# Label sums on TensorE, and gated residuals formed in token order with spread gates and bias products

### Which function is being tuned?

```python
x = x * select_mask(x, cond)                 # top 64 of 128 channels, per batch
# block 1: modulated attention and MLP, gates per batch and feature
sh1, sc1, g1, sh2, sc2, g2 = split(silu(cond) @ Wc + bc, 6)
y = attention(modulate(ln(x), sh1, sc1))     # 16 heads of 8
x = x + g1[:, None, :] * (y @ Wo + bo)
x = x + g2[:, None, :] * (gelu(modulate(ln(x), sh2, sc2) @ W1 + b1) @ W2 + b2)
# block 2: graph attention, two directions d, keys 0..19
self_feat = concat(x, cond or 0) @ W_self.T + b_self
for d in (0, 1):
    A = adj if d == 0 else swap(adj)
    label_bias = A @ w_bias + b_bias         # sum over the 11 labels
    aff = where(A.sum(-1) > 0, q k^T, NEG) + label_bias
    out += softmax(aff) @ ...
x = x + relu(self_feat + out)
# block 3: FiLM attention (one head) and MLP
x = x + (attn(film(rmsnorm(x))) @ proj_w + proj_b)
x = x + gelu(film(rmsnorm(x)) @ mlp_w1 + mlp_b1) @ mlp_w2 + mlp_b2
```

### What was edited?

The label sums become products. The edge tensor is laid out with (key, label) pairs on partitions, in three groups of 11, 11 and 10 keys; ScalarE casts each from int32 to float32, and TensorE multiplies them with a block matrix that holds the label weights and ones, so that label bias and edge count of all chunks stand in two PSUM quarters. VectorE forms the masked bias in two halves and transposes it once; ScalarE copies it into the layout that the softmax reads.

The gates of block 1 are computed a second time with batches on partitions, the bias is added by GpSimd, and 32 transfers spread each batch's row over its 32 token partitions. The output and down projections give token-ordered tiles directly, with the biases put into PSUM ahead by a product of ones with three bfloat16 parts of the bias. The gate is then a multiply in token order, followed by an add to `xres`; the transposes between them are gone, and so is the late bias add of GpSimd (`b2`). The loads are split and reordered, ten of the idle products are gone, and `TURNS` is another order on every engine.

```diff
...

+            sp.dma_start(w1s[:, 0:W1AT["wq"]], ...).then_inc(ld_wc, 16)
+            sp.dma_start(wblk[...], wblk_d).then_inc(ld_wblk, 16)
+            for g, n in enumerate(GROUPS):
+                sp.dma_start(adjs[g][0:NL * n, :], adjT[g, 0:NL * n, :]).then_inc(ld_adj[g], 16)
+            sp.dma_start(w3s[:, 0:W3AT["wq"]], ...).then_inc(ld_films, 16)
+            sp.dma_start(w2s[:, 0:W2AT["wsv"]], ...).then_inc(ld_wsq, 16)
...
-            sp.dma_start(adjs[:, :, :], adj.rearrange("(t p) e -> p t e", p=P)).then_inc(ld_adj, 16)
+            sp.wait_ge(gates_done, 1)
+            for b in range(B):
+                sp.dma_start(gates[S * (b % BT):S * (b % BT) + S, b // BT, :],
+                             gaten[b:b + 1, :].unsqueeze(1).to_broadcast([1, S, 2 * D])).then_inc(ld_gates, 16)
...

+            for g, n in enumerate(GROUPS):
+                act.wait_ge(ld_adj[g], 16)
+                act.activation(adjf[g][0:NL * n, :], adjs[g][0:NL * n, :], ACT.Copy).then_inc(adj_float, 1)
...
+            act.activation(gaten[:, :], a_hi[1][0:B, :], ACT.Copy).then_inc(gates_in, 1)
...
+                elif name == "edge":
+                    act.wait_ge(edge_in, 3)
+                    src = edges[S * i:S * i + S, :, :, :].rearrange("p a (g b2) s -> p a g b2 s", b2=2)
+                    for b2 in range(2):
+                        for j2 in range(2):
+                            at = S * (2 * j2 + b2)
+                            last = act.activation(edgeb[i][at:at + S, :, :, :], src[:, :, :, b2, :], ACT.Copy)
+                    last.then_inc(edge_done, 1)
...

-            def edge_bias(part, c):
+            def edge_bias(part):
+                half, r = part // 2, 2 * S * (part // 2)
+                if part in (0, 2):
+                    dve.wait_ge(edge_mm, 1)
+                    at[half]["noedge"] = step(dve.tensor_scalar(noedge[:, half, :],
+                        edge_sum[half][2 * S:P, :], 0.0, NEG, ALU.is_le, ALU.mult))
+                elif part in (1, 3):
+                    dve.scalar_tensor_tensor(out=edges[r:r + 2 * S, 1, :, :], in0=edge_sum[half][0:2 * S, :],
+                        scalar=colof("bedge")[0:2 * S, :], in1=noedge[:, half, :], op0=ALU.add, op1=ALU.add)
+                else:
+                    dve.transpose(edges[:, 0, :, :], edges[:, 1, :, :]).then_inc(edge_in, 1)
...
             def gate(m, c):
-                dve.scalar_tensor_tensor(out=xm[c], in0=b_lo[c], scalar=colof(name), in1=g,
-                                         op0=ALU.add, op1=ALU.mult).then_inc(side[c], 1)
+                if m == 0:
+                    dve.wait_ge(ld_gates, 16 * B)
+                at[c]["gated"] = step(dve.tensor_tensor(xm[c], b_lo[c],
+                    gates[:, T * c:T * c + T, D * m:D * m + D], ALU.mult))
+
+            def add_gated(c):
+                dve.wait_ge(dve_step, at[c]["gated"])
+                dve.tensor_tensor(xres[c], xm[c], xres[c], ALU.add).then_inc(x_ready[c], 1)
...

-            keep_clock(a_lo[3], 4)
...
-            keep_clock(b_lo[3], 6)
+            for g, n in enumerate(GROUPS):
+                pe.wait_ge(adj_float, g + 1)
+                for c in CH:
+                    even = S * (1 - c % 2)
+                    last = pe.matmul(edge_sum[c // 2], wblk[0:NL * n, g, even:even + P],
+                                     adjf[g][0:NL * n, CW * c:CW * c + CW],
+                                     start=(g == 0 and c % 2 == 0), stop=(g == len(GROUPS) - 1 and c % 2 == 1))
+            last.then_inc(edge_mm, 1)
...
+            def bias_rows(dst, k):
+                pe.matmul(dst.rearrange("p (t d) -> p t d", d=D), onesb[:, :],
+                          biasb[:, k, :].unsqueeze(1).to_broadcast([PARTS * B, T, D]), start=True, stop=False)
...
+            def mlp_down(m, i, c):
+                pe.wait_ge(gelu_done[c], MLP * m + max(i + 1, 2))
+                if i == 0:
+                    bias_rows(b_lo[c], m + 1)
+                for t in range(T):
+                    last = pe.matmul(b_lo[c][:, P * t:P * t + P], hid[c][:, i, P * t:P * t + P],
+                                     w("w2", i), start=False, stop=((i, t) == (MLP - 1, T - 1)))
...
                 elif name == "wo0":
-                    pe.matmul(b_lo[c], w1of("wo"), yT[c], start=True, stop=True)
+                    bias_rows(b_lo[c], 0)
+                    for t in range(T):
+                        last = pe.matmul(b_lo[c][:, P * t:P * t + P], yT[c][:, P * t:P * t + P], w1of("wo"),
+                                         start=False, stop=(t == T - 1))
-                elif name in ("res0", "res1"):
-                    turn(a_lo[c], lambda t: xm[c][:, P * t:P * t + P], c).then_inc(turned[c], 1)
...
-    "dve": "1101030212 01310203s3 02s2132010 ...
+    "dve": "sss0010121 30s1002121 3s320s0221 ...
```

More of the change, by code:

```diff
@@ L43 @@
 NL = 11
+KG = 11
+GROUPS = (KG, KG, S - 2 * KG)
 VW = R * DH + R
@@ L81 @@
             *_parts("stats3", 2), ("apply3", 0), *_parts("mod3", 2), ("res3", 0)],
-    "pool": [("rstd0", 0), *_parts("v0", 4), ("rstd1", 0), *_parts("v1", 4), *_parts("v2", 4), ("ysum", 0), ("ysum", 1), ("rstd2", 0), ("rstd3", 0), ("b2", 0)],
+    "pool": [("rstd0", 0), *_parts("v0", 4), ("rstd1", 0), *_parts("v1", 4), *_parts("v2", 4), ("ysum", 0), ("ysum", 1), ("rstd2", 0), ("rstd3", 0)],
 }
[L86 to L89, removed]
+SHARED = {"act": [("last", 0), ("films", 0), *_parts("selT", PARTS), *_parts("zero", NC), *_parts("edge", NC)],
+          "dve": [*_parts("edge", 5), ("qself", 0)],
+          "pool": [*_parts("bias", PARTS), ("bout", 0), ("bvp", 0), *_parts("flags", NC)]}
 TURNS = {
[9 rows of a table removed]
+    "pe": "0213010001 1201022321 1233300201 0330110122 3122310233 0000323010 0011101110 1100210002 2231101003 "
+            "3313221003 3313222310 2011202233 0322003322 3221103332 2003301121 0223312331 1332211110 3313322020 "
+            "0210321111 3021333022 3212000011 2311111000 3120332323 3222223233",
+    "act": "ssssss000s 1112220033 010311s012 2322313320 3000ss1110 1s01000s10 2233003111 23200s0213 0211322233 "
+            "3202020333 1012212313 2331111333 3222200011 1332232011 1000133222 332",
+    "dve": "sss0010121 30s1002121 3s320s0221 0302313011 3122230023 3103010020 2003113111 2311200323 2021132230 "
+            "3130000013 3221203000 2030121311 2202230333 0102001233 0111133323 2110212101 3132102101 3232031032 "
+            "1021031012 1310302012 1010313023 2123122323 2323323232 33220123",
+    "pool": "s01sss2s30 00011s2211 3ss3223031 230000000s 1111101120 2332321033 2033122312 3213232013 2",
 }
@@ L135, with build @@
 MEMBERS = BT * (NT - 1)
-def build(nc, x, cond, condT, adj, cols, w1, w2, w3, consts, selT_d, rows, wb, out):
+def build(nc, x, cond, condT, adjT, wblk_d, cols, w1, w2, w3, consts, selT_d, rows, brows, out):
     ctx = ExitStack()
@@ L341, in _ @@
             chain(pool.memset(half[:, :], -0.5))
+            chain(pool.memset(onesb[:, :], 1.0))
             pool.wait_ge(clip_set, 2)
@@ L348, in _ @@
             pool.wait_ge(ld_cols, 16)
[L349 to L354, removed]
+            for k, part in enumerate((0, 1, 3, 4)):
+                pool.tensor_scalar(mcol[:, k:k + 1], colof("bc", part), float(k % 2), None, ALU.add)
+            pool.tensor_copy(mcol[:, 5:6], colof("f1b", 1))
+            pool.tensor_copy(mcol[:, 7:8], colof("f2b", 1))
+            pool.tensor_scalar(mcol[:, 4:5], colof("f1b", 0), 1.0, colof("n1w"), ALU.add, ALU.mult)
+            pool.tensor_scalar(mcol[:, 6:7], colof("f2b", 0), 1.0, colof("n2w"), ALU.add, ALU.mult)\
                 .then_inc(mcol_done, 1)
@@ L364, in _, with bias_part @@
             pool.tensor_scalar(bqs[:, 3:4], colof("bq3"), D ** -0.5, None, ALU.mult).then_inc(bqs_done, 1)
+            def bias_part(k):
+                own = biasb[B * k:B * k + 1, :, :].rearrange("k m d -> k (m d)")
+                left = brow[:, :] if k == 0 else brest[:, 1, :]
+                if k == 0:
+                    pool.wait_ge(ld_brow, 32)
+                    chain(pool.memset(biasb[:, :, :], 0.0))
+                if k < PARTS - 1:
+                    chain(pool.tensor_copy(own, left))
+                    chain(pool.tensor_copy(brest[:, 0, :], own))
+                    chain(pool.tensor_tensor(brest[:, 1, :], left, brest[:, 0, :], ALU.subtract))
+                else:
+                    pool.tensor_copy(own, left).then_inc(biasb_done, 1)
+                    pool.wait_ge(biasb_done, 1)
             def inverse_root(n, c):
@@ L411, in stage @@
                     pool.wait_ge(pool_add[c], add_at["both"])
+                elif name == "bias":
+                    bias_part(i)
                 elif name == "bout":
@@ L454, in _ @@
             last.then_inc(mods_done, 1)
+            for c in CH:
+                last = act.memzero(vb[0][c][:, :, :, :, 0:R * DH])
+            last.then_inc(zeroed, 1)
             def evac_qkv(a, part, c):
@@ new lines, in edge_bias @@
+            def edge_bias(part):
```

(74 more changed lines are left out.)

212 lines of the change are left out of this document (92 added, 120 removed), and 9 rows, old and new, of the table TURNS.

### What does the profiler show before the change?

One profiled execution on the slowest core, in us unless ns is written; L12 is line 12 of the kernel. 1 busy time (PEld: TensorE's weight loads), 2 busy tenths in 40 slices (PEclk: granted clock), 3 DMA queues, 4 the chain that ended last, 5 costly groups with the idle time before them and its releaser, 6 DMA issues.

```text
span 158.2 us, 5534 instructions
## 1 busy us (share of the span) xinstructions
PE 133.6 (84%) x2190; PEld 105.1 (66%) x2190; DVE 128.0 (81%) x439; ACT 99.8 (63%) x210; POOL 79.1 (50%) x260
## 2 busy tenths in 40 slices
PE   7999589888975999997999997794699448989992
PEld 4888448666544777775878785573487337669891
DVE  0478898999999999997556947998998999699711
ACT  3593699999688948756799897671254200374340
POOL 3075325878845202483658878888854131202800
PEclk9999956999999999999999999999659985899999
DMA  4999400000000000000000000000000000000004
GB/s 139 305 404 300 177 6 2 6 0 4 4 0 4 0 0 6 0 0 4 0 6 0 4 4 4 4 2 4 6 4 2 4 0 0 0 2 4 0 0 133
DMA packets 4634, 6.11 MB, mean 39 GB/s; under 512 B 704, under 2 KB 3936, under 8 KB 4480
## 3 DMA queue, kind: packets, MB, share of 16 engines
q1 hardware_dynamic: 3872, 5.47, 10.3%
q10 hardware_dynamic: 736, 0.30, 0.7%
HBM read 5.24 MB, written 0.52 MB: 36 GB/s over the span
## 4 chain that ended last, share of the span: by engine, by line
DVE 38%; PE 33%; POOL 19%; issue 7%; ACT 1%; POOLq 0%; DVEq 0%
POOL vb L289 17%; PE bank L883 6%; PE bank L1027 5%; PE bank L942 4%; PE bank L1014 3%; DVE pr L727 3%; DVE st L644 3%; DVE mx L723 3%; PE bank L987 2%; PE bank L952 2%; DVE edgeb L590 2%; DVE y L747 2%; PE bank L944 2%; PE bank L893 2%; DVE xm L682 2%
## 5 line engine op out<-in xcount | busy, mean ns | idle before, releaser
L289 POOL COPY vb<-vS 32x64 f32<-32x64 f32 x192 | 50.3, 262 | 17.5 <-DVE vS L691 6.3
L369 POOL TENSOR_TENSOR rstd<-var,half 128x2 f32<-128x2 f32 x16 | 11.6, 725 | 40.9 <-DVE var L652 20.4
L473 ACT ACTIVATE kx<-bank,kbias,cst 128x160 f32<-128x160 f32 (+1 forms) x48 | 21.0, 531 | 0.0
L987 PE MATMUL bank<-cst,pr 128*128 128x128 f32 x96 | 16.0, 304 | 3.6 <-ACT pr L483 3.3
L483 ACT ACTIVATE pr<-pr 128x320 f32<-128x320 f32 (+1 forms) x24 | 12.0, 520 | 9.3 <-DVE pr L727 9.2
L493 ACT ACTIVATE pr<-bank,col 128x256 f32<-128x256 f32 x32 | 13.2, 475 | 5.7 <-PE bank L1014 5.7
L987 PEld LDWEIGHTS bank<-cst,pr 128*128 128x128 f32 x96 | 11.7, 154 | 6.6 <-ACT pr L483 4.4
L487 ACT ACTIVATE kx<-bank 128x512 f32<-128x512 f32 x24 | 14.0, 598 | 3.0 <-PE bank L987 3.0
L463 ACT ACTIVATE qT<-bank,bqs 128x256 f32<-128x256 f32 x16 | 7.7, 479 | 12.8 <-PE bank L944 12.7
L974 PE MATMUL bank<-kx,qT 32*32 32x80 f32 (+1 forms) x768 | 12.9, 249 | 3.1 <-issue 1.3
L974 PEld LDWEIGHTS bank<-kx,qT 32*32 32x32 f32 x768 | 9.2, 104 | 6.1 <-issue 4.7
(11 more groups left out here) (168 smaller groups left out, 327.0 us busy)
## 6 DMA issues: line engine op xcount, KB each, us to landing
adjs<-in_adj SPq DMA_DIRECT2D x1, 1408.0 KB, 11.5
w3s<-in_w SPq DMA_DIRECT2D x1, 1024.0 KB, 7.5
w1s<-in_w SPq DMA_DIRECT2D x1, 768.0 KB, 8.7
w2s<-in_w SPq DMA_DIRECT2D x1, 512.0 KB, 9.1
out<-xres SPq DMA_DIRECT2D x4, 128.0 KB, 2.0
w1s<-in_w SPq DMA_DIRECT2D x1, 384.0 KB, 5.4
xin<-in_x SPq DMA_DIRECT2D x2, 128.0 KB, 2.8
xin<-in_x ACTq DMA_DIRECT2D x2, 128.0 KB, 3.1
```

What stands on the lines that cost most here:

```text
L289: return eng.tensor_copy(vb[buf(a)][c][S * r:S * r + S, :, b4, :, DH * r:DH * r + DH], src[:, :, :, DH * r:DH * r + DH])
L369: pool.tensor_tensor(rstd[c][:, :], var[c][:, :], half[:, :], ALU.pow).then_inc(rstd_done[c], 1)
L473: last = act.activation(kx[i][c][:, :, r, 0:kn], b_hi[c][:, 0:CB * kn].rearrange("p (b k) -> p b k", k=kn), ACT.Identity, bias=kbias[:, a, ...
L987: last = pe.transpose(bank[c][i][:, P * g:P * g + P], w[c][:, i, g, :, :].rearrange("p r k -> p (r k)"), ident)
```

### How long did it take before?

| what | value |
|---|---|
| median time (lowest, highest) | 160.08 us (159.47, 161.41) |
| profiled execution: time, span | 159.94 us, 158.2 us |
| PE busy | 133.6 us (84%), 2190 instructions |
| VectorE (DVE) busy | 128.0 us (81%), 439 instructions |
| ScalarE (ACT) busy | 99.8 us (63%) |
| GpSimd (POOL) busy | 79.1 us (50%) |
| mean granted clock of TensorE | 0.935 |
| HBM read, written | 5.24 MB, 0.52 MB |
| chain that ended last | DVE 38%, PE 33%, POOL 19%, issue 7% |

### What was predicted before the run?

VectorE was taken to bound the kernel from 30 to 80 us, with TensorE close behind and then limiting the gain. 160.1 - 7 - 1 + 0.5 = 152.6 us; predicted 152.5 us, between 147 and 158.5.

### Did it help?

The kernel now needs 2.3% more time.

The changed kernel takes 162.97 us (median of four runs, 162.34 to 163.90) against 159.78 us in the same session. The ratio is 1.0226 with a 95% interval of 1.0139 to 1.0312, so it is slower, by 1.4% to 3.1%, where 7.5 us less had been forecast. Ratios leave out single executions that fell in a slower state, so they differ a little from the ratio of the medians, which is 1.020 here. The profiled execution has a span of 160.7 us against 158.2 us.

The account below looks back on a forecast made before the run.

Parts of the forecast that it names:

- some 0.5 us: Prologue: three label steps ahead of the first mask multiply on VectorE may give back this much time.
- the strongest way to the other side: Prologue: late transfers start the kernel 5 us later, gate transfers hold the first residual, 162 us; slower by over 2%: 0.08.
- the gain behind the start: From 30 to 80 us about 7 us come out, limited by TensorE; about 1 us more at the end.
- Relief of VectorE: 30 to 80 us: label-sum passes of 14.4 us go, new passes cost under 3 us, about 11.5 us less work.
- the 1 us forecast for the end: At the end, down products no longer wait for the last gelu passes, saving about 1 us.
- TensorE as the new limit: 30 to 80 us: TensorE's 5.3 us idle plus net 1.5 us shed limit the gain to about 7 us.
- ScalarE has room for its copies: ScalarE gets the casts and sixteen small copies, mostly where it has room after 40 us; no cost given.
- The gated residual: TensorE loses sixteen transposes, 3.5 us; split products and twelve bias products give back perhaps 2 us, net 1.5 us.

### Why was the prediction wrong?

**The main cause.** The forecast was 152.5 us, and 162.97 us were measured. The change makes the channel mask, and with it the whole main part, wait for the edge tensor. In the kernel before the first mask multiply starts at 16.23 us, in the changed kernel at 22.58 us. With the load, the cast and the products of the edge tensor left out of the changed kernel, it starts at 16.9 us and the kernel takes 155.54 us, 0.9750 of the kernel before (0.9699 to 0.9801), where the changed kernel takes 1.0226 of it (1.0139 to 1.0312). The start comes 5.7 us sooner and the time falls by 7.4 us (7.6 by the ratios). So the late start is more than the whole loss, and the rest of the change gains.

**The step that failed.** The prediction gave the prologue "some 0.5 us", for three label steps on VectorE ahead of the first mask multiply, and put the wait for load, cast and label products at nothing. The start moved by 6.35 us. The three steps were sized well: where they alone stood ahead of the mask multiply it started 0.64 us late. The rest was named, as the strongest way to the other side: casts and label products ahead of the mask products in TensorE's queue, 5 us if the transfers land late. That is what happened, and it stood as the unlikely case. The 162 us given for it agree with the measured time in part by luck. They also had the gate transfers holding the first residual, and in the changed kernel its gate multiply, at 51.7 us, waited for none of them, while the gain behind the start was half of what was forecast. Two pieces make up the late start.

- 3.7 us is the rate of the transfers. The edge groups have 121, 121 and 110 rows. With zero rows added up to 128, in the block matrix too, the last cast starts at 12.97 us instead of 17.21, the mask multiply at 18.87 us, and the kernel takes 159.28 us against 162.97. From 8 to 16 us the changed kernel has a full DMA share and yet a low rate (the columns are length, busy time of PE, PEld, DVE, ACT and POOL, granted clock, DMA share, GB/s):

```profile
8.00:12.00 4.00, 1.64 (x12) 1.09 (x10) 3.59 (x17) 0.67 (x1) 1.46 (x8) 1.00 1.04 234
12.00:16.00 4.00, 3.47 (x9) 2.46 (x10) 1.53 (x7) 1.44 (x2) 0.00 (x0) 0.60 1.03 229
```

The same stretches with 128 rows:

```profile
8.00:12.00 4.00, 3.05 (x19) 2.38 (x18) 3.19 (x13) 2.73 (x4) 1.98 (x9) 1.00 1.04 404
12.00:16.00 4.00, 4.00 (x20) 3.51 (x19) 3.62 (x18) 3.35 (x10) 0.41 (x2) 1.00 1.04 321
```

From 8 to 12 us it is 234 against 404 GB/s. The trace's record of semaphore increments shows how the work was spread. The first edge group lands, after one early step at 3.69 us, in eleven steps from 9.70 to 11.30 us, and padded in sixteen, from 7.80 to 9.95 us; the other two groups likewise have eleven and sixteen. The four loads behind the groups, three of 128 rows and one of 32, have sixteen steps each and land in two parts in the changed kernel, five steps of each between 8.9 and 11.0 us and the other eleven between 17.1 and 19.6 us. So five of the sixteen engines passed the groups by and ran ahead on later loads, whose products stand behind the label products in TensorE's queue. The Trainium skill, page "DMA: Bandwidth & Descriptors", in the section on why a DMA increments its semaphore by 16, says that a transfer is spread over the largest number of engines up to 16 that divides its row count. By that rule the groups of 121 and 110 rows go to 11 engines each and 128 rows to 16. The trace agrees, with its eleven and sixteen steps. The number of engines is not all of it: packets of 4 KB also took longer, 281 ns in the mean against 185 ns with the rows padded, and why they did stays open.

- 2.6 us is what is left when the rows are padded: 0.6 us for VectorE's three steps and 2.0 us (18.87 - 16.87, the latter with the label work left out) for the label products, which take 5.42 us of TensorE in the padded kernel, in front of the mask products. Moving the whole label work behind the masks did not help: the mask multiply started at 16.88 us, but VectorE then waited 6.7 us for the products and the kernel took 163.56 us (ratio 1.0242).

TensorE's queue was not the only one. The score of the mask is copied by ScalarE behind the casts, so the mask was finished at 19.8 us instead of 15.4, and `selT`, the other operand of the mask products, landed at 19.4 us behind the edge groups.

**Relief of VectorE.** The prediction took about 11.5 us net off VectorE; it measured 128.0 - 116.5 = 11.5 us. The small new passes cost 2.3 us where under 3 us were estimated. That the two numbers agree so well is partly luck. The passes taken away are 17.3 us by their lines, as three groups of 1.2, 1.0 and 0.7 us had not been counted, and 17.3 - 2.3 is 15.0 us; but busy time counts a moment once in which two passes overlap, and less of VectorE's work overlaps in the changed kernel: its lines add up to 144.4 us before and 129.6 us after. The transpose, taken as one of 128x512, is one of 128x256.

**The gain behind the start.** The prediction put it at about 7 us between 30 and 80 us and 1 us at the end. It measured 142.0 - 138.1 = 3.9 us in the changed kernel and 142.0 - 136.5 = 5.5 us with the label work left out. This term is the second that was mis-sized. To the last gate multiply of block 1 the changed kernel was well ahead: 86.04 - 16.23 = 69.8 us before, 82.75 - 22.58 = 60.2 us after. It did not keep that lead. The copies with which GpSimd spreads the values of the two graph attentions begin at 65.17 us before and 71.18 us after, 48.9 and 48.6 us behind the first mask multiply, so the first chunk reached them no earlier. In the kernel before, GpSimd's timeline:

```profile
65.17 3.41 POOL L289 COPY vb<-vS 32x64 f32<-32x64 f32 x12 [3.54 <-DVE vS L691]
...
113.93 2.81 POOL L289 COPY vb<-vS 32x64 f32<-32x64 f32 x8
```

and in the changed one:

```profile
71.18 8.33 POOL L302 COPY vb<-vS 32x64 f32<-32x64 f32 x28 [1.09 <-issue]
...
118.80 1.49 POOL L302 COPY vb<-vS 32x64 f32<-32x64 f32 x4
```

They end near 116.7 and 120.3 us, 51.6 and 49.1 us after they began, and from there to the end the two kernels need 41.5 and 40.4 us. So the 3.9 us come to 0.3 us before the copies, 2.5 us in them and 1.1 us behind them; the 1 us forecast for the end agrees with the last. That this row of copies took back the lead is read from these timelines; no run tested it.

**TensorE as the new limit.** The prediction let TensorE cap the gain. In the changed kernel TensorE is busy for 19.32 us from 60 to 80 us, where it was 18.97 us, which fits, but the cap is not shown: the gain stayed below it. ScalarE is not what held it. With the label work and ScalarE's sixteen copies, 6.6 us, both left out, the ratio was 0.9747 (0.9664 to 0.9830), and 0.9750 with the label work alone left out, while TensorE was busy for 19.72 of 20 us from 60 to 80 us. Whether TensorE or GpSimd's copies behind it set the pace was not taken apart. That ScalarE has room for its copies was wrong by the trace, as it was busy for 18.75 us of that stretch, but leaving them out gave 0.8 us by the medians and nothing by the ratios.

**The gated residual.** The prediction credited it with 1.5 us net of TensorE work. The transposes' group fell by 3.7 us (5.2 to 1.5 us) but the bias products brought 3.3 us, and the down products of block 1 split by token tile take 8.4 us, as unsplit. So 0.4 us is left of the 1.5. By itself, put on the kernel before, this part took 161.96 us, a ratio of 1.0132 (1.0064 to 1.0200), so it costs time instead of saving it. Its 32 transfers are not the main reason: with the gates set to a constant instead, the ratio was 1.0151 (1.0086 to 1.0216). The reason stays open.

**The sum.** 160.1 + 6.4 - 3.9 is 162.6 us, against 162.97 measured; the forecast had 160.1 + 0.5 - 8.

### What carries over to other kernels?

Work moved off a full engine is paid where it lands: before moving it into a prologue, follow the last byte that it needs through cast and product to the first instruction of the main part, and count what stands behind it in every queue that it enters: here TensorE's, ScalarE's and that of the loads. For a load that has become urgent, try all 128 rows, with zeros if need be; here 6% to 16% more rows made the last group usable 4.2 us sooner. And where a second engine is nearly as busy as the first, take its idle time as an upper bound of the gain and not as the gain: here VectorE lost 11.5 us, TensorE's idle time and what was to be taken off it allowed some 7 us, and 3.9 us came out behind the start.

### What did the runs show of the hardware?

- Transfers of 121 and 110 rows of 4 KB kept the DMA share at 1.03 to 1.04 while moving 229 to 234 GB/s; with 128 rows of 4 KB it was 1.04 at 404 and 321 GB/s. A full DMA share is no sign of a full rate. The loads of 121 and 110 rows landed in eleven steps and those of 128 rows in sixteen.
- The 32 transfers that spread one row of 1 KB each over 32 partitions were issued by SyncE about 0.78 us apart, from 22.3 to 46.5 us, and kept the DMA share at 0.75 from 30 to 40 us while only 43 GB/s were moved. With the label work left out, leaving them out as well took the median from 155.54 to 154.82 us, 0.7 us, with intervals that overlap.
- TensorE's granted clock was 0.60 from 12 to 16 us in the changed kernel, a mean of its two levels, 1.2 and 2.4 GHz, after TensorE had been idle for 2.9 us waiting for the first cast. In the padded kernel, with an idle time of 0.95 us there, it stayed at 1.00 over the same stretch.
